# Order of two GpSimd products in a fused state-space and expert layer

**Trace summary.** The page is one execution under the profiler, slowest core; times in us unless marked ns, Lnnn a source line. Parts: engine busy times, 40 slices in busy tenths (PEclk is TensorE's granted clock), DMA queues, the critical chain, the costliest instruction groups (busy, mean ns, idle before and its releaser), DMA issues. The chain is left out here.

```text
span 1333.4 us, 26249 instructions
## 1 busy us (share of the span) xinstructions
PE 1189.2 (89%) x7740; PEld 912.7 (68%) x7740; DVE 1144.5 (86%) x1604; ACT 774.7 (58%) x1683; POOL 1102.1 (83%) x1029
## 2 busy tenths in 40 slices
PE   5878999998999999998999988998999989999781
PEld 4456777766777777776777766776677766777540
DVE  7756989988899979997899889897888978989887
ACT  6875665556554665566555755566544665545562
POOL 0022989889999988989998998799988987999997
PEclk8889999999999999999999999999999999999755
DMA  8433446554557446744574457444654457556647
GB/s 251 162 111 111 133 129 176 169 188 119 162 145 223 131 139 162 231 132 122 164 238 133 133 150 231 134 134 112 198 185 128 136 149 219 149 156 193 178 128 256
DMA packets 131214, 216.67 MB, mean 162 GB/s; under 512 B 14992, under 2 KB 49936, under 8 KB 131056
## 3 DMA queue, kind: packets, MB, share of 16 engines
q10 hardware_dynamic: 73728, 134.25, 33.3%
q1 hardware_dynamic: 43696, 61.96, 14.0%
q0 software_dynamic: 13632, 18.62, 8.1%
HBM read 186.47 MB, written 28.31 MB: 161 GB/s over the span
## 5 line engine op out<-in xcount | busy, mean ns | idle before, releaser
L431 POOL TENSOR_TENSOR arena<-arena,c_rep 128x512 f32<-128x512 f32 x512 | 689.8, 1393 | 74.9 <-DVE arena L1073 68.9
L1073 DVE TENSOR_TENSOR_SCAN arena<-bank,carry,arena 128x512 f32<-128x512 f32 x512 | 651.7, 1273 | 13.7 <-ACT bank L718 13.5
L1352 PEld LDWEIGHTS bank<-xgT,wring 128*128 128x128 f32 x4288 | 519.2, 194 | 118.9 <-issue 70.5
L1352 PE MATMUL bank<-xgT,wring 128*128 128x128 f32 x4288 | 538.8, 279 | 38.9 <-DMA wring<-in_w_all 17.2
L718 ACT ACTIVATE bank<-arena,a_neg 128x512 f32<-128x512 f32 x512 | 354.1, 692 | 99.9 <-DVE arena L1073 41.5
L1064 DVE TENSOR_TENSOR arena<-bank,b_rep 128x512 f32<-128x512 f32 x512 | 351.3, 686 | 30.5 <-PE bank L1368 7.6
L740 ACT ACTIVATE th<-bank 128x256 f32<-128x256 f32 x284 | 108.6, 382 | 348.0 <-PE bank L1352 323.7
L1322 PE MATMUL bank<-wring,hid 128*128 128x256 f32 x1072 | 274.0, 387 | 22.5 <-POOL hid L446 22.4
L1368 PE MATMUL bank<-stack,pick 128*128 128x512 f32 x512 | 272.9, 537 | 7.4 <-DVE arena L1064 7.4
L446 POOL TENSOR_TENSOR hid<-gt,ue 128x256 f32<-128x256 f32 x284 | 258.6, 911 | 16.7 <-DVE gt L1085 14.8
L1322 PEld LDWEIGHTS bank<-wring,hid 128*128 128x128 f32 x1072 | 193.4, 190 | 84.0 <-POOL hid L446 44.0
(11 more groups left out here) (183 smaller groups left out, 768.1 us busy)
## 6 DMA issues: line engine op xcount, KB each, us to landing
arena<-delta_d ACTq DMA_DIRECT2D x512, 256.0 KB, 3.8
wring<-in_w_all SPq DMA_DIRECT2D x64, 384.0 KB, 6.3
xn<-in_x SPq DMA_DIRECT2D x4, 1024.0 KB, 9.8
xn_d<-xn SPq DMA_DIRECT2D x4, 1024.0 KB, 5.4
results<-sr SPq DMA_DIRECT2D x4, 1024.0 KB, 11.1
parts_d<-spare SPq DMA_DIRECT2D x16, 256.0 KB
stack<-parts_d SPq DMA_DIRECT2D x16, 256.0 KB, 4.8
out<-arena SPq DMA_DIRECT2D x8, 512.0 KB, 3.0
```

The lines of the kernel that those rows point to most:

```text
L431: pool.tensor_tensor(p_ring[:, s % P_RING, :], h_ring[:, s % H_RING, :], of_chunk(c_rep, c, 2), ALU.mult).then_inc(s_hc, 1)
L1073: v.tensor_tensor_scan(out=h_ring[:, s % H_RING, :], data0=a_bank[s % 2][:, :], data1=b_ring[:, s % B_RING, :], initial=carry[:, q:q + 1], ...
L1352: ins = pe.matmul(bank[:, m * SW + r * SLOT:m * SW + (r + 1) * SLOT], wring[:, 2 * j + r, (2 * m + h) * P:(2 * m + h + 1) * P], xgT[:, i % ...
```

**Starting point.**

| | before |
|---|---|
| median of 3 runs | 1339.98 us (1332.83 to 1341.99) |
| profiled execution, its own time | 1335.25 us |
| span of that execution | 1333.4 us |
| TensorE matmuls busy | 1189.2 us (89%) |
| VectorE busy | 1144.5 us (86%) |
| GpSimd busy | 1102.1 us (83%) |
| ScalarE busy | 774.7 us (58%) |

**Task.**

```python
xn = layernorm(x)                                # x: 4096 tokens x 256
# state-space branch, 128 channels, 64 states
def step(h, inputs):                             # 4096 steps in order
    u_t, d_t, b_t, c_t = inputs
    dA = exp(d_t[..., None] * A)
    h = dA * h + (d_t * u_t)[..., None] * b_t[:, None, :]
    y = einsum('bdn,bn->bd', h, c_t)
    return h, y
s = xn' + ((y + u * D) * silu(right)) @ W_down + b_down
# expert branch: 8 experts, 2 for each token, hidden width 1024
hid = silu(xn @ w1[e]) * (xn @ w3[e])
g = silu(sum over the token's experts of weight * (hid @ w2[e]))
out = x + s * g
```

**Patch.** In GpSimd's loop, the expert work of the pair before (the hidden product L446 and the gather of rows L419) is issued ahead of that pair's product of the scan with C (L431).

```diff
             for s in range(PAIR_COUNT):
                 if s:
+                    after_turns(BY_PAIR[s - 1])
                     state_by_c(s - 1)
-                    after_turns(BY_PAIR[s - 1])
                 if s > 1:
                     after_outs(BY_PAIR[s - 2])
```

**Effect.** About level: a run takes 0.34% less time than it did.

The changed kernel is faster by a third of a per cent: 1332.20 us (median of 20 runs) against 1337.24 us (20 runs of the kernel before), ratio 0.9966, 95% interval 0.9949 to 0.9982. Of 1337.24 us that ratio makes 4.5 us, between 2.4 and 6.8. Run again later beside 21 runs of the kernel before it gave 0.9966 once more (0.9950 to 0.9982).

A forecast was written before the change was run, and what follows sets the result against it. No engine alone was the limit: from 400 to 650 us TensorE was 93% busy, GpSimd 91%, VectorE 89%, tied pair by pair. Gaining 10 us and giving back about 2 us made minus 8 us: 1332 us, from 1314 to 1349.

The forecast's parts named there:

- Wait removed: TensorE's waits for GpSimd's expert product: about 20 of 22.4 us go, as the product comes about 1.4 us earlier.
- How much reaches the end: From TensorE's removed wait to the kernel's end: half passes, 10 us, because the scans are nearly as busy as TensorE.
- What is given back: At the reductions, scan products about 0.9 us later cost about 2 us, with some three pairs of slack.
- The way to the other side: Where GpSimd has caught up, VectorE's gate holds back finished scans' products: 40 us lost, half reaching the end, about 1352 us.

**Why the prediction was right in direction, and where its terms were off.**

The main cause: TensorE reads an expert product three or four pairs after its step and GpSimd, working through its list in order, used to deliver it behind the pair's scan product, which the reductions read four to seven pairs after. Issuing it first cut the matmuls' wait for it from 22.4 to 7.0 us, and the time fell by 0.34%, 4.5 us of 1337.24. With only that product put ahead, and the gather of rows left behind, the ratio was 0.9973; with only the gather put ahead it was 0.9998. With the product one place later than in the kernel before, the matmuls waited 90.2 us and the kernel took 1419.87 us, 6.0% more.

The forecast was minus 8 us, from three terms: 20 us of wait removed, half of it passed on to the end, 2 us given back. The sign held, and the terms erred in both directions.

- **Wait removed.** I took about 20 of the 22.4 us as removed; it was 15.4 us. Ten waits were left. The reason given, that waits of 0.8 us in the mean are shorter than the 1.4 us gained, overlooked that the longest of the 28 was 2.5 us; why these ten were left was not followed.
- **How much reaches the end.** I let half through, since the scans are nearly as busy as TensorE. This step failed. With the reductions one pair later, so that they hold little back, putting the expert product first took 11.7 us off the matmuls' wait for expert products (18.8 to 7.1 us) and about 12.5 us off the time (ratio 0.9859 against 0.9952, some 9 to 16 us), where half of 11.7 us would have been 5.9 us. With the product one place later than in the kernel before, 67.8 us more of wait went with about 81 us more of time. So about the whole of the wait reaches the end, and VectorE's high busy share did not halve it. The traces fit that: in the changed kernel VectorE's gate products waited 73.4 us for ScalarE's tanh, and that tanh 312.3 us for TensorE's products, so much of VectorE's idle time hangs on TensorE.
- **What is given back.** I took 2 us, from the 9.6 us of weight-load waits and "some three pairs of slack". This term was mis-sized by a factor of four: what the swap of the two products took off, 0.34% with the reduction as it was and 0.93% with it one pair later, put the term at 8 us (3 to 12). The slack is there on the average and not where it counts. At places where GpSimd has a bias addition of 2.4 us or a scatter of 1.6 us in its list it works without waiting for anyone, and the next reduction waits for it: at 416 us TensorE came 0.48 us earlier than in the kernel before, waited 1.63 us instead of 1.00 us, and went on 0.14 us later. The prediction also named one consumer too few. Between 150 and 1245 us the matmuls' wait for scan products rose by 3.2 us with the swap (2.3 to 5.5 us), and a new wait of 4.9 us came in, of the output products for ScalarE's copy, which stood behind ScalarE's own wait for GpSimd's work on the next chunk. With the later reduction the swap added nothing to the first and 1.7 us to the second. That makes 8.1 us against 1.7 us, a difference of 6.4 us, most of the 8; these are sums of waits in single executions, and no run took the new wait away alone, so the share of each path stays open.
- **The way to the other side.** GpSimd holding a finished scan back until the gate is done was feared to cost up to 20 us, and the prediction guessed that it mostly takes the place of the next wait for a scan. It does wait so: 81.6 us for gates instead of 14.8 us, while its wait for scans went from 68.9 to 2.2 us. The 20 us did not come. But the guess was right only in the main: at 394 us GpSimd stood 0.94 us for a gate with a finished scan beside it, took up the pair's work 0.14 us later than in the kernel before though VectorE was 0.48 us earlier, and this is the 0.14 us by which the reduction at 416 us came later. What this wait costs over the whole kernel is part of the 8 us and was not measured by itself.

The Trainium skill states in "PSUM — Partial Sum Buffer", section "Engine vs sequencer instructions", that the queues of ScalarE, VectorE and GpSimd are strictly first in, first out. The trace agrees: with the product first, GpSimd stood 65 times for a gate, 81.6 us in all, and only once (2.2 us) for a scan.

So 15.4 us of wait removed, passed on in full, less 8 us (3 to 12), would give 7 us (3 to 12), against 4.5 us measured with an interval from 2.4 to 6.8 us. The half taken for the passing-on and the 2 us taken for the giving-back had nearly cancelled, and that the forecast came within 4 us of the measured gain is luck. So is the time itself, 1332 us forecast and 1332.20 us measured: the forecast set out from 1339.98 us, the median of three runs, where twenty runs gave 1337.24 us, and took off more than the change gives.

**What to carry to other kernels.**

When an engine with a single queue serves two consumers, put first what is read first, and count the distance from production to reading for both; an idle figure of the serving engine says little, as its waits change their name and their sum follows the span. After such a swap look at once at every other consumer of the engine: moving the reduction one pair later was worth 0.48% alone and 1.07% together with the swap, so the two edits were worth more together (1.41%) than one by one (0.34% and 0.48%). Size slack where the serving engine has its longest extra work, not from averages.

**What the runs showed of the hardware.**

GpSimd's rows overlap: in the changed kernel the scan product that starts at 414.38 us and lasts 1.83 us is still running when the next product starts at 415.61 us, and the reduction starts at 416.27 us, at the first one's end. For a consumer the end of the row counts, not the start of the next. The Trainium skill, "GPSIMD Engine Reference", section "2.1 Instruction dispatch", says that each core of the engine begins the next instruction when its share of the last is done, and that completion holds back only who waits on the semaphore; the overlap of 0.60 us agrees.

A longer row was not a slower engine here. The same scan product took from 1078 to 1877 ns in the changed kernel. At 409.97 us, ahead of the scatter, it lasted 1.26 us and the next product began 1.23 us after it; at 414.38 us, behind the scatter, it lasted 1.83 us, and the next began 1.23 us after it again. So GpSimd's pace was the same behind the scatter, and the product reached its consumer 0.57 us later. Why the end comes later there was not tested.
